# New order of group 0's opening: low parts behind the normalisations, half-width low-weight passes, and a ramp of four products

**Trace summary.** How to read it: one execution, slowest core, us unless ns; L and a number is a source line. 1 busy time by engine, 2 the same in 40 slices (tenths; PEclk the granted TensorE clock), 3 DMA queues, 4 the chain that set the end, 5 groups by cost and what they waited for, 6 DMA issues and landing times.

```text
span 322.8 us, 3972 instructions; the slowest of 8 cores (321.6 to 322.8 us)
## 1 busy us (share of the span) xinstructions
PE 313.0 (97%) x1413; PEld 259.5 (80%) x1413; DVE 210.0 (65%) x308; ACT 162.6 (50%) x264; POOL 199.3 (62%) x182
## 2 busy tenths in 40 slices
PE   4799999999999999999999999999999999999996
PEld 3698888787888888888888888888888888888885
DVE  4775888999736876786424695789521586765113
ACT  3589979812824359526504437833902437842000
POOL 4459899999993188545850358745790328746410
PEclk9999999999999999999999999999999999999999
DMA  7999203240025032040025015040013100000002
GB/s 194 278 320 307 76 3 130 67 130 2 0 97 164 0 130 66 2 131 0 7 94 161 0 23 174 1 132 1 1 65 118 79 0 3 0 0 0 2 32 97
DMA packets 11475, 24.92 MB, mean 77 GB/s; under 512 B 1216, under 2 KB 1472, under 8 KB 10944
## 3 DMA queue, kind: packets, MB, share of 16 engines
q1 hardware_dynamic: 11456, 24.67, 24.1%
HBM read 20.46 MB, written 4.21 MB: 76 GB/s over the span
## 4 chain that ended last, share of the span: by engine, by line
PE 78%; DVE 9%; ACT 9%; issue 2%; DMA 1%; POOL 0%; ACTq 0%; DVEq 0%
PE psum L969 25%; PE psum L970 25%; PE psum L968 25%; ACT w_hi L435 2%; DVE w_lo L752 1%; ACT pair_hi L438 1%; PE psum L976 1%; ACT ex L513 1%; DMA res<-x_tok 1%; ACT psum L515 1%; DVE y_raw L775 1%; DVE xn L732 1%; DVE y_raw L793 1%; DVE y_raw L796 1%; ACT psum L463 1%
## 5 line engine op out<-in xcount | busy, mean ns | idle before, releaser
L968 PE MATMUL psum<-pair_hi,w_hi 128*128 128x512 f32 x304 | 118.5, 390 | 0.1
L969 PE MATMUL psum<-pair_lo,w_hi 128*128 128x512 f32 x304 | 118.4, 390 | 0.0
L970 PE MATMUL psum<-pair_hi,w_lo 128*128 128x512 f32 x304 | 118.4, 389 | 0.0
L968 PEld LDWEIGHTS psum<-pair_hi,w_hi 128*128 128x128 f32 x304 | 57.1, 188 | 12.6 <-issue 0.5
L969 PEld LDWEIGHTS psum<-pair_lo,w_hi 128*128 128x128 f32 x304 | 57.1, 188 | 11.9
L970 PEld LDWEIGHTS psum<-pair_hi,w_lo 128*128 128x128 f32 x304 | 57.1, 188 | 11.7
L513 ACT ACTIVATE ex<-psum,vecs 128x512 f32<-128x512 f32 x32 | 24.8, 774 | 51.7 <-PE psum L970 51.7
L271 POOL TENSOR_TENSOR pair_lo<-pair_raw,pair_hi 128x512 fp32r<-128x512 f32 x32 | 41.6, 1317 | 10.1 <-ACT pair_hi L438 9.8
L775 DVE TENSOR_TENSOR_SCAN y_raw<-ones,carry,psum 128x512 f32<-128x512 f32 x32 | 39.2, 1268 | 0.6
L319 POOL TENSOR_TENSOR y_raw<-y_raw,qq 128x512 f32<-128x512 f32 x16 | 20.7, 1295 | 20.6 <-DVE qq L782 19.7
L316 POOL COPY carry<-y_raw 128x2 f32<-128x2 f32 x16 | 3.5, 217 | 46.7 <-DVE y_raw L775 46.7
(11 more groups left out here) (78 smaller groups left out, 489.6 us busy)
## 6 DMA issues: line engine op xcount, KB each, us to landing
res<-x_tok SPq DMA_DIRECT2D x16, 256.0 KB, 4.6
res<-x_t SPq DMA_DIRECT2D x4, 1024.0 KB, 6.0
out_t<-res SPq DMA_DIRECT2D x15, 256.0 KB, 2.0
w_raw<-weights SPq DMA_DIRECT2D x3, 1024.0 KB, 13.7
w_raw<-weights SPq DMA_DIRECT2D x2, 1536.0 KB, 22.1
xn<-x_t SPq DMA_DIRECT2D x6, 512.0 KB, 5.5
rows<-stat_rows SPq DMA_DIRECT2D x3, 512.0 KB, 4.9
w_raw<-weights SPq DMA_DIRECT2D x4, 256.0 KB, 5.8
```

The lines of the kernel that those rows point to most:

```text
L968: pe.matmul(to, w_hi[:, n, c], hi[:, c], start=(c == 0), stop=False)
L969: pe.matmul(to, w_hi[:, n, c], lo[:, c], start=False, stop=False)
L970: return pe.matmul(to, w_lo[:, n, c], hi[:, c], start=False, stop=(c == CB - 1))
```

**Timings so far.**

- time, median of 3 runs: 331.57 us (331.32 to 331.69)
- span of the profiled execution, slowest core: 322.8 us (cores 321.6 to 322.8)
- granted TensorE clock, mean: 0.999 to 1.000 on every core
- TensorE busy: 313.0 us, 97% of the span
- VectorE, ScalarE, GpSimd busy: 210.0, 162.6, 199.3 us
- first 8 slices of 8.07 us, TensorE busy in tenths: 4 7 9 9 9 9 9 9

**Task.**

```python
xn = _layernorm(x)
# attention: linear, with running sums along the tokens
qkv = einsum('btc,ec->bte', xn, Wqkv) + bqkv
q, k = elu(q * scale) + 1, elu(k * scale) + 1
y = q * cumsum(k * v) / clip(sum_d(q * cumsum(k)), 1e-3)
attn = einsum('btc,ec->bte', y, Wproj) + bproj
# ffn: token shift, then gated squared relu
xr = mu_r * xn + (1 - mu_r) * xn_prev
xk = mu_k * xn + (1 - mu_k) * xn_prev
ffn = sigmoid(xr @ W_r) * (square(relu(xk @ W_k)) @ W_v)
out = x + attn + ffn
```

**Modification.** The ramp ahead of the first transpose has four products in place of seven, and two in place of one between the transposes of tiles 0 and 1; the wait for the identity moves behind the first ramp. GpSimd takes the low parts of weight blocks 0 and 1 behind the second normalisation, and those of blocks 2 to 5 behind the fourth; those of blocks 8 and 9 move to VectorE. VectorE prepares the vectors between the normalisations of tiles 2 and 3, and their load is issued one place earlier. ScalarE rounds weight block 3 behind the copies of tiles 0 and 1. TensorE does the low-weight pass of blocks 0 and 1 by halves, the first halves ahead of block 2.

```diff
@@ -15,7 +15,7 @@
 DENOM_EPS = 1e-3
 BANKS = 8
 RING = BANKS - 1
-RAMP = 7
+RAMP = 4
 SBUF_ALIGN = 32
 G = 512
 CB = 4
@@ -40,7 +40,7 @@
 
 W_BATCHES = [(0, 1), (1, 2), (2, 3), (3, 4), (4, 8), (8, 12), (12, 16), (16, 22), (22, 28)]
 
-W_LO_POOL = [0, 1, 2, 3, 4, 5, 8, 9, 10, 11, 12, 13, 14, 15, 16, 17, 19, 21, 23, 25, 27]
+W_LO_POOL = [0, 1, 2, 3, 4, 5, 10, 11, 12, 13, 14, 15, 16, 17, 19, 21, 23, 25, 27]
 W_LO_DVE = [n for n in range(NJ) if n not in W_LO_POOL]
 
 VEC_Q, VEC_K, VEC_V, VEC_MU_R, VEC_MU_K, VEC_PROJ = range(6)
@@ -228,8 +228,8 @@
             load_tile(0, 2)
             load_weights(2)
             load_tile(0, 3)
+            sp.dma_start(vecs[:], vectors).then_inc(vec_loaded, 16)
             load_weights(3)
-            sp.dma_start(vecs[:], vectors).then_inc(vec_loaded, 16)
             for b in range(4, len(W_BATCHES)):
                 load_weights(b)
 
@@ -340,15 +340,16 @@
             pool.wait_ge(consts_ready, 1)
             tile_inverse(0)
             tile_inverse(1)
+            pool.wait_ge(tile_norm, 2)
             w_low(0)
+            w_low(1)
             tile_inverse(2)
             tile_inverse(3)
-            for n in range(1, 6):
+            pool.wait_ge(tile_norm, TILES)
+            for n in range(2, 6):
                 w_low(n)
             for c in range(CB):
                 xk_low(0, c)
-            w_low(8)
-            w_low(9)
             times_q(0, 0)
             w_low(10)
             w_low(11)
@@ -542,9 +543,9 @@
             tile_high(1)
             w_high(1)
             w_high(2)
-            w_high(3)
             tile_copy(0)
             tile_copy(1)
+            w_high(3)
             tile_high(2)
             tile_high(3)
             tile_copy(2)
@@ -821,17 +822,19 @@
             tile_moments(2)
             tile_moments(3)
             tile_normalise(2)
-            tile_normalise(3)
-            tile_low(2)
             dve.wait_ge(vec_loaded, 16)
             dve.tensor_scalar(rest[:], vecs[:, VEC_MU_R * CB:(VEC_MU_K + 1) * CB], -1.0, 1.0, ALU.mult, ALU.add)
             dve.tensor_scalar(vecs[:, 0:2 * CB], vecs[:, 0:2 * CB], scale_b, None, ALU.mult).then_inc(vec_ready, 1)
+            tile_normalise(3)
+            tile_low(2)
             tile_low(3)
             dve.wait_ge(vec_ready, 1)
             for c in range(CB):
                 token_shift(0, c, xk_prev, VEC_MU_K, xk_done)
             w_low(6)
             w_low(7)
+            w_low(8)
+            w_low(9)
             k_whole(0, 0)
             running_sums(0, 0)
             q_whole(0, 0)
@@ -970,13 +973,13 @@
                 return pe.matmul(to, w_lo[:, n, c], hi[:, c], start=False, stop=(c == CB - 1))
 
 
-            pe.wait_ge(ident_ready, 1)
             def ramp(count):
                 for _ in range(count):
                     pe.matmul(psum[:, 0], ka_hi[:, 0, 0:P], ka_hi[:, 0], start=True, stop=True)
 
             pe.wait_ge(ramp_ready, 1)
             ramp(RAMP)
+            pe.wait_ge(ident_ready, 1)
 
             def transpose_tile(t):
                 pe.wait_ge(tile_norm, t + 1)
@@ -1000,14 +1003,14 @@
                 for c in range(CB):
                     first_pass(w_hi, lo, n, c, tokens)
 
-            def low_by_high(n):
+            def low_by_high(n, tokens):
                 weights_ready(n)
                 for c in range(CB):
-                    done = first_pass(w_lo, hi, n, c, slice(0, G), stop=(c == CB - 1))
-                done.then_inc(mm[JOBS[n][0]], 1)
+                    last = first_pass(w_lo, hi, n, c, tokens, stop=(c == CB - 1 and tokens != first_half))
+                return last
 
             transpose_tile(0)
-            ramp(1)
+            ramp(2)
             transpose_tile(1)
             ramp(1)
             pe.wait_ge(xs_hi_done, 2)
@@ -1016,6 +1019,8 @@
             pe.wait_ge(xs_lo_done, 2)
             high_by_low(0, first_half)
             high_by_low(1, first_half)
+            low_by_high(0, first_half)
+            low_by_high(1, first_half)
             high_by_high(2, first_half)
             high_by_low(2, first_half)
             transpose_tile(2)
@@ -1028,7 +1033,7 @@
             pe.wait_ge(xs_lo_done, 4)
             for n in range(FIRST):
                 high_by_low(n, second_half)
-                low_by_high(n)
+                low_by_high(n, second_half if n < 2 else slice(0, G)).then_inc(mm[JOBS[n][0]], 1)
 
             for g in range(GROUPS):
                 for n, (m, e) in enumerate(JOBS):
```

**Estimate beforehand.** TensorE was taken to bound the kernel, busy 294.89 of 298.40 us after the opening. Gains of 0.9, 1.3 and perhaps 0.2 us summed to 2.2 to 2.4 us, less 0.1: 329.4 us, range 328.7 to 330.7.

**Effect.** New time over old: 0.9951, so close to no change.

| | before | after |
|---|---|---|
| time, median | 331.56 us (331.32 to 331.69, 4 runs) | 329.90 us (329.64 to 330.36, 4 runs) |
| ratio, 95% interval | | 0.9951 [0.9936, 0.9965] |
| span of the profiled execution | 322.8 us | 327.9 us (its own time: 329.64 us) |
| mean granted clock, by core | 0.999 to 1.000 | 0.964 to 0.972 |

The change takes 1.66 us off. Executions in which one die ran at a clearly lower granted clock than the other (364 to 371 us) are left out of every time and ratio here. The two profiles can't be compared end to end: the one of after was taken at a lower granted clock than the one of before. This is the page of after, first its span and TensorE's busy time, then the granted clock in 40 slices.

The account below looks back on a forecast made before the run.

Parts of the forecast that it names:

- The second normalisation's 1.49 us: Opening, tile 1: 1.49 us against 0.55 for the first, beside GpSimd's low part; tile 1 normalised near 7.5 instead of 8.4.
- First term, the ramp: Opening: four ramp products and the low part put behind start the first real products near 9.6, not 10.51: 0.9 us gained.
- Second term, the wait ahead of tile 3: TensorE's 1.27 us idle before tile 3's transposes is filled: another 1.3 us, perhaps 0.2 us of small gaps.
- The bridge: From opening to end: TensorE is busy 294.89 of 298.40 us, so an earlier hand-over moves the end by nearly as much.
- the weights of block 4 would land too late: Opening, counter-risk: block 4's weights may land too late for ScalarE to follow; may give back some tenths.
- The low parts of blocks 8 and 9 on VectorE: Counter-risk: they queue ahead of block 0's running sums, which free a bank; may give back some tenths.
- The slower outcome: Opening: shorter ramp leaves real products at the ramp's pace, doubling some 28 half-width ones; about 3 us, ending near 332.5 us.

**Why the prediction was right in size and direction, and where its reasons failed.**

The prediction said 329.4 us, a gain of 2.2 us; the measured time was 329.90 us, a gain of 1.66, inside its range of 328.7 to 330.7.

**The main cause.** In the kernel before, VectorE's normalisation of tile 3 and its preparation of the vectors ran beside GpSimd's low parts of the weights, and both took far longer than alone; now they don't overlap. The fourth normalisation falls from 1.48 to 0.55 us on every core, and tile 3's transposes follow tile 2's by 0.99 us instead of 1.93. The preparation of the vectors falls from 0.65 and 1.34 us to 0.16 and 0.22 and no longer stands ahead of tile 3's low part, so ScalarE's first token shift follows these transposes by 3.12 us instead of 4.01. With these orders alone, and ramp and product order as before, the kernel took 0.9953 [0.9940, 0.9965] of the time before, at the full clock; the whole change took 0.9954 [0.9939, 0.9969] there. This is shown for the orders together and at the full clock only. The executions of the comparison, 0.9951, ran at another clock, and what the parts are worth there is argued below.

The Trainium skill (SBUF — State Buffer, SBUF: two separate sides) calls the port pair that VectorE and GpSimd share an exclusive lock, held for a whole instruction. The rows agree in that a VectorE operation of 0.55 us, started 0.06 us behind a GpSimd one of 1.27 us, took 1.49 and ended 0.28 us behind it.

**The second normalisation's 1.49 us: not a cause.** The prediction counted it as a wait of tile 1. It was that long on four of the eight cores of the profile before and on one of eight when that kernel was profiled again; the others took 0.55 us. Tile 1's transposes started 4.05 us behind the first ramp product on the four cores with the long one, and 4.30 us on the four with the short one: TensorE was still at its ramp and tile 0, and came no later for it.

**First term, the ramp: 0.9 us forecast, 0.40 measured.** The first real product came 5.62 us behind the first ramp product before and 5.22 after, as means of the eight cores; when both kernels were profiled again, it was 5.50 and 5.36. The step that failed took the 1 us by which tile 0's transposes move for the gain of the whole chain. Tile 0's did move by 1.0 us (3.11 to 2.12), and tile 1 was normalised at 2.98 us, as forecast. But tile 1's transposes moved by only 0.4 (4.17 to 3.77): there are now two ramp products ahead of them, 1.20 us in one core, and they hold TensorE for 0.8 us after tile 1 is normalised. The prediction left the added ramp product out of its sum.

**Second term, the wait ahead of tile 3: 1.3 us and 0.2 of small gaps forecast, 1.18 measured.** From the first real product to the first one behind the opening it took 14.09 us before and 12.91 after. The 1.27 us of idle time is gone; part of the rest is a lower clock from 18 us on in the measured executions. At the full clock, on another chip, this stretch took 12.53 us, and the term was 1.56 against the profile of before. So this term was right, for TensorE's hand-over.

**The bridge, "an opening that hands over earlier should move the end by nearly as much": wrong at the full clock.** There TensorE waited for GpSimd's low part of weight block 17 (0.3 us idle on most cores, which puts the block's first product 0.5 us late) and for VectorE's of block 22 (0.4 and 0.6), before the change and after it. The half passes, added to the orders, brought the hand-over, TensorE's first product behind the opening, forward by 0.88 us and the last product by 0.0; the whole change brought it forward by 1.75 us and the last product by 1.40. With the two low parts cut to a quarter the last product came 1.19 us earlier still. The prediction saw the 294.89 busy us of 298.40 behind the opening and passed over the rest. Of it 2.6 us lie behind the last product and 0.75 and 0.14 us ahead of blocks 17 and 22 on core 0, which these figures are from; these waits are the point where another chain, starting with ScalarE's first token shift, catches TensorE. It also credited the vector preparation with nothing, though it held tile 3's low part and with it ScalarE's start back by 0.9 us.

**Why the sum came out nevertheless.** In the executions that were timed for the comparison the changed kernel's clock was 0.962 to 0.972, with 0.81 in stretches. In its profile TensorE shows no idle stretch over 0.05 us behind the opening on any core: it is the slower side. Then the end does follow the hand-over, which came 1.58 us earlier (19.71 to 18.13), close to the measured 1.66. By this reading the half passes and the short ramp share in the 1.66 us: at the full clock they brought the hand-over forward by 0.88 and 0.43 us on top of the 0.57 us of the orders. This last link is argued, not shown: the clock of the executions of before in that comparison isn't on record, only that they took 331.6 us where the same kernel takes 324.7 to 324.8 at the full clock. That both kernels were longer by nearly the same, 6.7 to 6.9 and 6.8 us, speaks for the same clock. At the full clock the gain was 1.71 us, of the same size but by another route, and that the forecast would have held there too is luck.

**What it held against itself.** The prediction feared that the weights of block 4 would land too late. They did so on three of eight cores: in the measured profile ScalarE waited 0.57, 0.26 and 0.17 us for them on cores 2, 3 and 7, right ahead of its first shift, while TensorE waited for nothing. At the full clock it cost something on one core: ScalarE waited 0.53 us on core 7, which had the earliest block 4 of all (17.40 us) and yet its last product at 313.49, behind the mean of 313.40. The low parts of blocks 8 and 9 on VectorE held block 0's k by some 0.3 us on core 3 (three low parts until 26.78, ScalarE's part ready at 26.45), and TensorE waited for no bank. The slower outcome, real products at the ramp's pace, did not come: the first eight half-width products took 1.26 us as before.

**What to carry to other kernels.**

When a bottleneck engine is 97% busy, look where the remaining idle time lies and which engine ends it: a gain further up is passed on only until the next such wait, and the chain behind that wait has to be moved too. Order GpSimd's long SBUF operations behind VectorE's short ones on the critical path, not beside them; here the new orders without the rest gave the whole gain at the full clock. A long row is a cost only if something waits for it, and one core's row is not every core's: the 1.49 us of the second normalisation stood on half of the cores, and tile 1's transposes came no later there. Before two profiles are compared, compare their granted clocks, and count each core's marks from its own first load.

**What the runs showed that was not expected.**

**A 4-element VectorE operation can last through a whole run of GpSimd operations.** In the profile with the orders and the short ramp, core 5 took 323.7 us against 320.1 to 320.6 for the others. Its row variance, 4 elements wide and 0.58 to 0.60 us long on the seven others, took 5.59 us, until GpSimd, which had worked without a pause, came to an operation that waits for that very result. VectorE, core 5:

```profile
47.74 5.59 DVE L719 TENSOR_SCALAR mean_rstd<-mean_rstd 128x4 f32<-128x4 f32 x1
53.24 0.68 DVE L765 SCALAR_TENSOR_TENSOR psum<-ex,psum 128x512 f32<-128x512 f32 x1
```

GpSimd on the same core meanwhile:

```profile
47.01 1.31 POOL L271 TENSOR_TENSOR w_lo<-w_raw,w_hi 128x512 fp32r<-128x512 f32 x1
48.27 1.30 POOL L271 TENSOR_TENSOR ka_lo<-ka_raw,ka_hi 128x512 fp32r<-128x512 f32 x1
49.52 1.30 POOL L271 TENSOR_TENSOR w_lo<-w_raw,w_hi 128x512 fp32r<-128x512 f32 x1
50.76 2.54 POOL L271 TENSOR_TENSOR pair_lo<-pair_raw,pair_hi 128x512 fp32r<-128x512 f32 x2
53.41 1.01 POOL L284 TENSOR_TENSOR mean_rstd<-mean_rstd,minus_half 128x4 f32<-128x4 f32 x1
```

That the port shared with GpSimd held it back is read from this overlap; no run shows it. TensorE then stood still for 2.09 us, and its next products took 0.77 and 0.63 us instead of 0.39. Its granted clock was 0.50 from 63.4 to 66.0 us, which is the 1.2 GHz level, where it had been 1.00 from 55 to 61 us: a stall of a 4-element operation cost the core 3.2 us.

```profile
63.38 0.77 PE L971 MATMUL psum<-pair_hi,w_hi 128*128 128x512 f32 x1 [2.09 <-DVE w_lo L753]
63.95 0.63 PE L972 MATMUL psum<-pair_lo,w_hi 128*128 128x512 f32 x1
```

The stretch from 63.4 us on (stretch, length, PE busy with count, clock, DMA share, GB/s):

```profile
63.40:66.00 2.60, 2.60 (x6) 0.50 0.64 109
```

On core 4 of that run the same operation came 0.51 us ahead of a boundary between two GpSimd operations and took 0.60 us; on core 5 it came 0.53 us ahead of one and missed it. The kernel before met this in none of its 16 traced cores. Single cores 2 to 4 us longer than the rest, some at a mean clock of 0.995, also lie behind the four long executions with the ramp put back and one of the changed kernel's at 324.65 us; that these are the same stall was not traced. In all, 6 of the 38 executions of the changed kernel and its variants at the full clock had such a core, and none of the 49 of the kernel before. So the new orders seem to have brought a stall of their own, which the medians hide.

**The granted clock depends on the chip or the moment.** The same kernel before took 331.56 us in one series and 324.66 to 324.84 us in two others, where all eight cores held 0.999 to 1.000. The changed kernel took 329.90 and 323.13 us. The difference between series, 6.7 to 6.9 us, is four times that of the change, and the ratio of the change, 0.9951 and 0.9954, is the same in both.
